# Shared expert spread over a step's gaps, two-slot expert weights, early x, and scan preparation in pieces

**Profiler page.** One profiled execution on the slowest core, in us unless ns is written; L12 is line 12 of the kernel. 1 busy time (PEld: TensorE's weight loads), 2 busy tenths in 40 slices (PEclk: granted clock), 3 DMA queues, 4 the chain that ended last, 5 costly groups with the idle time before them and its releaser, 6 DMA issues. The chain is left out here.

```text
span 2281.3 us, 27354 instructions
## 1 busy us (share of the span) xinstructions
PE 1925.4 (84%) x9178; PEld 1256.2 (55%) x9178; DVE 1410.7 (62%) x2231; ACT 953.3 (42%) x1661; POOL 738.7 (32%) x1085
## 2 busy tenths in 40 slices
PE   6887664998989797798989889699798979789896
PEld 3455343794448454495446556388444746469542
DVE  4766698564563599474554489667365469947411
ACT  1411672461222586262141288155142268436121
POOL 1155166432110056461210036472201016645201
PEclk9989655998999898898999999799899989899898
DMA  5337000000213163211032247210121318310483
GB/s 232 117 123 254 0 1 1 1 2 24 95 72 111 63 225 128 98 33 39 37 116 78 79 150 237 92 38 20 57 93 44 128 48 278 117 66 30 186 316 114
DMA packets 54736, 224.76 MB, mean 99 GB/s; under 512 B 6080, under 2 KB 6080, under 8 KB 46272
## 3 DMA queue, kind: packets, MB, share of 16 engines
q1 hardware_dynamic: 45440, 198.80, 24.8%
q0 software_dynamic: 5120, 16.78, 2.2%
q10 hardware_dynamic: 4032, 7.34, 0.9%
HBM read 183.32 MB, written 39.58 MB: 98 GB/s over the span
## 5 line engine op out<-in xcount | busy, mean ns | idle before, releaser
L1858 POOL TENSOR_TENSOR Y<-Y,HC 128x1024 f32<-128x1024 f32 x120 | 282.9, 2358 | 334.0 <-DVE HC L1284 334.0
L1273 DVE TENSOR_TENSOR_SCAN HS<-DA,ps 128x1024 f32<-128x1024 f32 x128 | 292.5, 2285 | 40.0 <-ACT DA L1636 28.2
L907 PE MATMUL ps<-ring,XBT 128*128 128x512 f32 x384 | 187.3, 601 | 3.8 <-DVE YB L1344 3.7
L1636 ACT ACTIVATE DA<-DL,AN 128x511 f32<-128x511 f32 x256 | 170.3, 714 | 27.6 <-DVE HS L1273 26.3
L1733 ACT ACTIVATE PD<-ps,NMX 128x128 f32<-128x128 f32 (+3 forms) x256 | 134.4, 528 | 93.9 <-DVE NMX L1420 89.5
L1420 DVE TENSOR_REDUCE NMX<-ps 128x1 f32<-128x128 f32 (+3 forms) x256 | 124.8, 489 | 72.5 <-PE ps L769 71.8
L508 PE MATMUL ps<-ring,XNT 128*128 128x512 f32 x384 | 167.4, 595 | 0.9 <-ACT VA L1574 0.9
L787 PE MATMUL ps<-V,PTD 128*128 128x33 f32 x1280 | 163.9, 261 | 0.0
L787 PEld LDWEIGHTS ps<-V,PTD 128*128 128x128 f32 x1280 | 162.5, 192 | 0.0
L623 PE MATMUL ps<-XNH,tern 128*128 128x512 f32 x352 | 145.2, 412 | 13.3 <-DVE tern L1186 7.1
L1773 POOL TENSOR_SCALAR RS<-MV 128x1 f32<-128x1 f32 x64 | 21.9, 342 | 399.8 <-DVE MV L992 399.7
(11 more groups left out here) (230 smaller groups left out, 4007.6 us busy)
## 6 DMA issues: line engine op xcount, KB each, us to landing
ring<-experts_dram SPq DMA_DIRECT2D x48, 1024.0 KB, 5.2
tern<-tern_q SPq DMA_DIRECT2D x33, 768.0 KB, 4.2
ring<-experts_dram SPq DMA_DIRECT2D x48, 512.0 KB, 6.0
RAW<-tern_dram SPq DMA_DIRECT2D x22, 768.0 KB, 4.9
ring<-wqkv_dram SPq DMA_DIRECT2D x4, 3072.0 KB, 10.3
XB<-xg SPq DMA_DIRECT2D x42, 256.0 KB, 5.9
yg<-YB SPq DMA_DIRECT2D x42, 256.0 KB, 5.6
tern_q<-tern SPq DMA_DIRECT2D x11, 768.0 KB, 7.5
```

Source lines behind the costliest of these rows:

```text
L907: last = pe.matmul(ps[:, g_bank(b)], XBT[:, b % 2, k], weights(b)[:, k * C:(k + 1) * C], start=(k == 0), stop=(k == NK - 1), skip_group_ch ...
L1273: v.tensor_tensor_scan(HS[:, q].rearrange("p j t -> p (j t)"), DA[:, q].rearrange("p j t -> p (j t)"), ps[:, 2 * q:2 * q + 2].rearrange("p ...
L1636: s.activation(DA[:, u % 2, jj, 1:T], DL[:, j, 1:T], ACT.Exp, scale=AN[:, j * NS + n:j * NS + n + 1]).then_inc(c_da, 1)
L1858: p.tensor_tensor(y, y, HC[:, q], ALU.add).then_inc(c_y, 1)
```

**Timings so far.**

| what | value |
|---|---|
| median of 3 runs | 2289.65 us |
| the profiled execution, own time | 2283.03 us |
| its span in the trace | 2281.3 us |
| TensorE (PE) busy | 1925.4 us, 84% |
| VectorE (DVE) busy | 1410.7 us, 62% |
| ScalarE (ACT) busy | 953.3 us, 42% |
| GpSimd (POOL) busy | 738.7 us, 32% |
| mean granted TensorE clock | 0.9 |

**Reference program.**

```python
x = x + attention(norm(x))              # 16 heads
x = x + ternary_ffn(norm(x))            # weights quantised to -s, 0, s
# selective scan
xz = norm(x) @ W_xproj.T                # rank 128, then B (16) and C (16)
delta = softplus(xz[:, :128] @ W_dt.T + b_dt)
h = exp(delta * A) * h + delta * B * x  # 16 states per channel, in order of time
y = sum(h * C) + x * D
# last layer: latent attention, then a mixture of experts
x = x + attention_latent(norm(x))
shared = expert(x2, sh_gate, sh_up, sh_down)     # x2 is the normed x
combined = sum over the top 2 of 7 routed experts, w[e] * expert(x2, e)
out = ... + shared + combined
# expert(x) = (silu(x @ wg) * (x @ wu) / 8) @ wd, inner width 256
```

**Modification.** The gate, up and down products of the shared expert are issued in parts before and between other work of the step; its weights stay in one slot of the ring, and the routed experts alternate between the other two. All 14 routed blocks run inside the scan, one unit later each. x of the next batch is loaded after the last use of x in the step. In the scan's preparation, the low-rank product is made in two halves of the tokens, Abs, Exp and Ln run channel block by channel block, the bias moves into the decay's activation, the split of the rows of C goes from VectorE to GpSimd, and the first state's input is made in two halves. The core of the diff:

```diff
         def pe_A(pe, experts):
             if experts:
                 pe_logits(pe)
-                pe_E_up(pe, 0)
-                pe_E_up(pe, 1)
             for i in range(NT):
                 pe_norm(pe, 0, i)
-            if experts:
-                pe_counts(pe)
-                for i in range(NT):
-                    pe_E_down(pe, i)
             for i in range(NT):
                 t_emptied(pe, ("norm", 0, i))
                 if i == 1 and experts:
-                    pe.wait_ge(e_acc, NT)
-                    pe.wait_ge(r_idx, 1)
+                    pe_counts(pe)
                 if i >= 2:
                     pe.wait_ge(rope_parts, 3 * (i - 1))
                     pe.wait_ge(qk_squared, i - 1)
...
                 pe_A_qkv(pe, i, 1).then_inc(qk_done, 1)
             for i in range(NT):
+                if i == 1 and experts:
+                    pe.wait_ge(r_idx, 1)
                 if i >= 2:
                     pe.wait_ge(v_copied, i - 1)
                 pe_A_qkv(pe, i, 2).then_inc(v_done, 1)
                 pe.wait_ge(a_exp, 3 * NP)
                 pe.matmul(ps[:, 7, 0:3], ONES[:], SABS[:], start=True, stop=True).then_inc(thr_sum, 1)
             pe_A_pv(pe, NP - 1)
-            if not experts:
+            if experts:
+                pe.wait_ge(a_exp, 3 * NP)
+                pe_E_part(pe, 0, 0, 0, NK)
+            else:
                 pe.wait_ge(late_loaded, 16)
             pe_project_A(pe)
...
             return 2 * (1 - m % 2)
         def pe_B(pe, experts):
-            for i in range(2, NT):
-                pe_norm(pe, 1, i)
+            if experts:
+                pe_E_part(pe, 0, 1, 0, 2)
+            pe_norm(pe, 1, 2)
+            if experts:
+                pe_E_part(pe, 0, 1, 2, 3)
+            pe_norm(pe, 1, 3)
+            if experts:
+                pe_E_part(pe, 0, 1, 3, NK)
             parts = (XNH, XNL)
             def up(m):
...
         def pe_C_prep(pe, experts):
-            if experts:
-                pe_block_up(pe, 0, 0, NK)
-            for i in range(NT):
-                pe_norm(pe, 2, i)
-            t_emptied(pe, ("norm", 2, NT - 1))
+            def low_rank(h):
+                half = slice(2 * P * h, 2 * P * (h + 1))
+                for k in range(NK):
+                    last = pe.matmul(ps[:, 5, half], wx[:, k], XNT[:, k, half], start=(k == 0), stop=(k == NK - 1),
+                                     skip_group_check=True)
+                last.then_inc(c_dr, 1)
+
+            def expert(n, k0, k1):
+                if experts:
+                    pe_E_part(pe, 1, n, k0, k1)
+
+            pe.wait_ge(b_g, NM)
+            expert(0, 0, NK)
+            pe_norm(pe, 2, 0)
+            expert(1, 0, 1)
+            pe_norm(pe, 2, 1)
+            expert(1, 1, 2)
+            t_emptied(pe, ("norm", 2, 1))
+            pe.wait_ge(x_added, NT + 2)
+            low_rank(0)
+            pe_norm(pe, 2, 2)
+            pe_norm(pe, 2, 3)
+            expert(1, 2, 3)
+            t_emptied(pe, ("norm", 2, 3))
+            pe.wait_ge(c_drs, 1)
+            low_rank(1)
+            expert(1, 3, NK)
             pe.wait_ge(x_added, 2 * NT)
-            for k in range(NK):
-                last = pe.matmul(ps[:, 7], wx[:, k], XNT[:, k], start=(k == 0), stop=(k == NK - 1))
-            last.then_inc(c_dr, 1)
-            for k in range(NK):
-                last = pe.matmul(ps[0:96, 5], wbc[:, k], XNT[:, k], start=(k == 0), stop=(k == NK - 1))
-            last.then_inc(c_bc, 1)
-            if experts:
-                pe_block_t(pe, 0)
-            pe.wait_ge(c_drs, 1)
+            pe.wait_ge(c_drs, 2)
             for j in range(NK):
                 pe.matmul(ps[:, z_bank(j)], wdt[:, tile(j)], DR[:], start=True, stop=True).then_inc(c_z, 1)
-            if experts:
-                pe_block_x(pe, 1)
-                pe_block_down(pe, 0)
-
-            pe.wait_ge(c_rb, 1)
-            for i in range(NT):
-                last = pe.transpose(ps[:, 7, i * 32:(i + 1) * 32], RB[:, tile(i)], ident[0:32, 0:32])
-            last.then_inc(c_bt, 1)
-            if experts:
-                pe_block_up(pe, 1, 0, NK)
-
+            for k in range(NK):
+                last = pe.matmul(ps[0:96, 7], wbc[:, k], XNT[:, k], start=(k == 0), stop=(k == NK - 1))
+            last.then_inc(c_bc, 1)
             for j in range(NK):
                 pe.wait_ge(c_u, j + 1)
                 for i in range(NT):
                     last = pe.transpose(ps[:, z_bank(j), tile(i)], U[:, j, tile(i)], ident)
                 last.then_inc(c_ut, 1)
-            if experts:
-                pe_block_t(pe, 1)
+                if j == 1:
+                    pe.wait_ge(c_rb, 1)
+                    for i in range(NT):
+                        last = pe.transpose(ps[:, 5, i * 32:(i + 1) * 32], RB[0:32, tile(i)], ident[0:32, 0:32])
+                    last.then_inc(c_bt, 1)
...
         def pe_C_b(pe, u):
             n, q = divmod(u, 2)
-            pe.wait_ge(c_ub, NT * (n + 1))
-            if u < 2:
-                pe.wait_ge(c_ut_out, NK)
-            else:
+            pe.wait_ge(c_ub, NT * (n + 2) if u else NT)
+            if u == 0:
+                pe.wait_ge(c_ut_first, 2)
+            elif u > 1:
...
         def pe_C_out(pe, experts):
-            if experts:
-                pe_block_t(pe, NB - 2)
-                pe_block_down(pe, NB - 2)
-                pe_block_t(pe, NB - 1)
             pe.wait_ge(c_yt, NK)
             for i in range(NT):
                 bank = t_bank(pe, ("y", i))
                 for j in range(NK):
                     last = pe.transpose(ps[:, bank, tile(j)], Y[:, j, tile(i)], ident)
                 last.then_inc(t_full, 1)
-                if i == 1 and experts:
-                    pe_block_down(pe, NB - 1)
+            if experts:
+                pe.wait_ge(c_hc, 2 * NS)
+                pe.wait_ge(m_y, NB)
+                pe.wait_ge(m_ht, NB)
+                pe_E_down(pe, 0)
             for i in range(NT):
                 pe_norm(pe, 3, i)
+                if experts and i != 2:
+                    pe_E_down(pe, i + 1 if i < 2 else i)
...
         def w_slots():
-            return 3 if crowded[0] else NR
+            return 2 if crowded[0] else NR
         def weights(b):
             if crowded[0]:
-                return ring[:, b % 3]
+                return ring[:, b % 2]
             n = b % NR
...
+        def pe_E_part(pe, m, n, k0, k1):
+            if m and k0 == 0 and not crowded[0]:
+                pe.wait_ge(e_ge if n else e_g1, m)
+            for k in range(k0, k1):
+                c = (n * NK + k) * EI + m * P
+                last = pe.matmul(ps[:, e_bank(m, n)], ring[:, 2, c:c + P], XET[:, k],
+                                 start=(k == 0), stop=(k == NK - 1))
+            if k1 == NK:
                 last.then_inc(e_up if n else e_gate, 1)
         def pe_E_down(pe, i):
             pe.wait_ge(e_ge, 2)
...
-            pe_C_row(pe, 0)
-            if experts:
-                pe_block_down(pe, 1)
             pe_C_b(pe, 0)
             if experts:
-                pe.wait_ge(m_y, 2)
+                pe.wait_ge(e_ge, 2)
             pe_C_b(pe, 1)
+            pe_C_row(pe, 0)
             for n in range(NS):
-                up = experts and 2 <= n < NB
-                down = experts and 2 <= n - 1 < NB - 2
+                up = experts and 0 <= n - 1 < NB
+                down = experts and 0 <= n - 2 < NB
                 if up:
-                    pe_block_up(pe, n, 0, 2)
-                if experts and 2 <= n + 1 < NB:
-                    pe_block_x(pe, n + 1)
+                    pe_block_up(pe, n - 1, 0, 2)
+                if experts and n < NB:
+                    pe_block_x(pe, n)
                 if n + 1 < NS:
                     pe_C_b(pe, 2 * n + 2)
                 if n:
                     pe_C_row(pe, n)
                 if up:
-                    pe_block_up(pe, n, 2, 3)
+                    pe_block_up(pe, n - 1, 2, 3)
                 if down:
-                    pe_block_t(pe, n - 1)
+                    pe_block_t(pe, n - 2)
                 if up:
-                    pe_block_up(pe, n, 3, NK)
+                    pe_block_up(pe, n - 1, 3, NK)
                 if down:
-                    pe_block_down(pe, n - 1)
+                    pe_block_down(pe, n - 2)
                 if n + 1 < NS:
                     pe_C_b(pe, 2 * n + 3)
...
         def v_A(v, experts):
-            if experts:
-                v_route(v)
-                v_E_gate(v, 0)
-                v_E_up(v, 0)
-                v.wait_ge(x_loaded, 16)
             for i in range(NT + 1):
                 if i < NT:
                     v_stats(v, 0, i, X[:, i])
                 if i:
                     v_normalize(v, 0, i - 1)
-                if i == 2 and experts:
-                    v_E_gate(v, 1)
-                    v_E_up(v, 1)
             if experts:
-                v_slots(v)
-                for i in range(NT):
```

(295 more changed lines are left out.)

91 lines of the change are left out of this document (35 added, 56 removed).

**After the run.** Run time went down by 4.6%.

| what | before | after |
|---|---|---|
| median, same chip | 2287.6 us (4 runs) | 2183.3 us (4 runs, 2178.76 to 2184.36) |
| ratio to before, 95% interval | | 0.9543 [0.9519, 0.9566] |
| span of the profiled execution | 2281.3 us | 2181.3 us |
| mean granted TensorE clock | 0.9 | 0.916 |

The account below looks back on a forecast made before the run. TensorE, 84% busy, was taken to bound the kernel. -19.5 us in each of three later steps and -4 us in the first, about -63 us, with some 4 us per step from the clock, gave 2215 us, range 2175 to 2255.

Parts of the forecast that it names:

- The opening: Start of each later step: shared expert's matmuls leave it, 23.5 us less; routing beside RoPE, 3 us back.
- The first term: Opening of each later step: moving the shared expert's gate, up and down matmuls out saves 23.5 us.
- The second: After the opening's normalisation: VectorE's routing shares the stretch with RoPE, 3 us back in each later step.
- What the products cost in their new place: Stretches where TensorE idles: 3 us put back for down products; filled gaps keep the clock up, some 4 us per step.
- The scan's preparation: First delta product to first scan: from 19.0 to an estimated 13 us, 6 us saved, in the first step too.
- one activation table: Scan preparation: one table, with Abs-Exp-Ln by channel block, counted among the reasons for the 6 us saved.
- The scan: Scan stretch, VectorE over 95% busy: four more blocks' elementwise work (0.83 us each) and a slower start, 4 us back.
- The tail: Behind the scan in each later step: 2 us less.
- The early load of x: Behind the last use of X and before the barrier: 2 us back in each later step.
- The rival: Two ring slots, not three: 14 blocks each wait 2.5 us in the scan, 105 us lost, 2320 us; slower 0.06.
- The sum: -19.5 us per later step, three times, -4 us in the first step: about -63 us; clock some 4 us per step.

**Why the prediction was right in its direction, and too small.**

The main cause of the measured 104 us is the move of the shared expert's products out of the opening of a step into stretches where TensorE idled, and their effect on TensorE's clock there. With the products, and the routing that goes with them, put back at the opening, the kernel took 2269.0 us instead of 2183.3 us: some 86 us of the 104 us. Of these, 61.5 us lie between the logits and the first scores of three steps, and some 17 us between the attention projection and the first delta product, where the clock fell again.

**The opening.** The prediction took 23.5 us out of each opening and gave 3 us back for routing beside RoPE. The traces show 22.6 us out and 2.8 us back. The first term held. The second held in size and not in its cause, which is luck: of the 2.8 us some 1.7 us are TensorE's clock. The opening no longer holds the gate and up products, and the first 16 matmuls of the QKV product, which now come behind the logits and the normalisation, take 8.66 us, where the 64 behind them take 27.71 us, or 6.9 us for 16. The granted clock at their start is 0.50; before the change, and with the products put back at the opening, it is 1.00 from the QKV product to the first scores. Routing itself adds its counts on TensorE, 0.35 us, and a wait of 0.39 us for ScalarE stands in the stretch.

```profile
1042.40:1044.00 1.60, 1.60 (x4) 0.50 0.00 0
1051.33 27.71 PE L513 MATMUL ps<-ring,XNT 128*128 128x512 f32 x64
```

The reading that half of the 16.18 us of gate and up ran at a low clock was wrong, though no term rests on it: the first 5 of 32 matmuls did, 4.4 us, and from 1086 to 1096 us the clock is 1.00.

**What the products cost in their new place: a term mis-sized, with the wrong sign.** The prediction put back 3 us for the down products and let a higher clock return 4 us. Measured, the products cost less than nothing: without the shared expert in the later steps the kernel took 2201.2 us, 18 us more than with it, or 6 us in a step. With only 32 of its matmuls of a step issued again, and nothing reading what they write, it took 2180.1 us. The granted clock shows why. Between the projection and the dense layer, in it, and from it to the first delta product it is 0.91, 0.98 and 0.79 without the matmuls, and 1.00 in all three with them. The levels are 1.2 and 2.4 GHz: behind a wait of 3.89 us the projection's 24 matmuls took 12.26 us before the change, and behind the 8 gate matmuls 10.57 us after it. Without the matmuls the stretch before the dense layer is 1.7 us longer, the dense layer some 2 us and the stretch ahead of the delta product 2.6 us: 19 us in three steps. The Trainium skill, "TensorE: Matmul & The Clock Gate", Part 1, says that activity of the array releases a gate that otherwise passes half of its pulses; the trace agrees, with 12.26 and 10.57 us for the same matmuls. The down products, 7.5 us of TensorE's time, cost little behind the scan: that stretch takes 35.7 us with them and 36.8 us in the kernel without a shared expert.

**The scan's preparation: the step that failed.** The prediction said that it saves 6 us, from 19.0 to 13 us, all of it from the first delta product to the first scan, and as much in the first step. That part saved 3.4 us, from 19.4 to 16.0 us (4.8 us in the first step). What keeps it at 16.0 us is read from the trace alone, as no run tried it. ScalarE makes Abs, Exp and Ln of all four channel blocks, to 1239.2 us, before the first decay. The first state's input is ready at 1242.25 us, but TensorE's program has the transposes of the third and fourth block ahead of it; they wait for VectorE, and TensorE is at the lower clock by then: 8 transposes take 1.92 us, where 8 took 1.04 us at 1236.55 us. An estimate from these rows: without the wait (1.5 us) and at the higher clock (0.9 us) the scan would start 2.4 us earlier.

```profile
1236.55 1.04 PE L694 MATMUL ps<-pack,U 128*128 128x128 f32 x8
...
1240.56 1.69 ACT L1677 ACTIVATE UBE<-UT,BT 128x256 f32<-128x256 f32 x4
1242.85 1.12 PE L694 MATMUL ps<-pack,U 128*128 128x128 f32 x4 [1.13 <-DVE U L1264]
1243.76 1.92 PE L724 MATMUL ps<-pack,UBE 128*128 128x128 f32 x8
```

But the stretch ahead of it, from the dense layer's end to the first delta product, for which the sum had nothing, fell from 21.8 to 13.5 us. The runs give two causes for most of it. The 8 matmuls for the rows of B and C stood ahead of the delta product; put back there alone they make that stretch 3.5 us longer, the step 3.2 us and the kernel 12 us. And the clock: without the shared expert's matmuls between the normalisations the stretch takes 16.0 us instead of 13.5 us. In the timeline of TensorE before the change the low-rank product (of the normalised tokens, ahead of the delta product), behind waits of 1.43, 2.21 and 0.19 us, took 6.40 us for 8 matmuls:

```profile
1288.22 0.66 PE L462 MATMUL ps<-pack,XN 128*128 128x128 f32 x4 [1.43 <-DVE XN L1010]
1291.09 1.12 PE L462 MATMUL ps<-pack,XN 128*128 128x128 f32 x4 [2.21 <-DVE XN L1010]
1292.40 1.11 PE L462 MATMUL ps<-pack,XN 128*128 128x128 f32 x4 [0.19 <-DVE XN L1010]
1294.19 6.40 PE L658 MATMUL ps<-XNT,pack 128*128 128x512 f32 x8 [0.68 <-ACT XNT L1032]
```

After the change its two halves took 1.97 and 1.99 us, and the first ran between the normalisations:

```profile
1220.48 1.02 PE L888 MATMUL ps<-XET,ring 128*128 128x512 f32 x2
...
1223.42 1.97 PE L660 MATMUL ps<-XNT,pack 128*128 128x256 f32 x8
...
1227.00 1.99 PE L660 MATMUL ps<-XNT,pack 128*128 128x256 f32 x8
```

The rest of these 8.3 us, some 2 us, fits the routed block that no longer stands there; no run took that apart.

The prediction also counted on one activation table for the preparation. Of this the traces show that ScalarE's table loads did not become fewer (17 before, 19 after). The one that stood between Exp and Ln, 1.28 us at 1310.49 us, is now made at 1220.22 us, during the normalisations, and the one behind Ln, at 1313.99 us, has moved into the scan:

```profile
1220.22 1.28 ACT L1628 ACT_TABLE_LOAD   x1
```

The Trainium skill, "ScalarE: Activation LUTs", section on table sets, lists Exp and Ln in one set; the trace agrees, with four channel blocks of Abs, Exp and Ln behind that one load.

**The scan.** Predicted 4 us more, measured 1.0 us. VectorE is busy 115.9 us of the 119.0 us against 113.1 us of 118.0 us before: the four blocks more came, as 2.8 us, and 1.8 us of VectorE's waits went.

**The tail, from the scan's end to the first query product.** Predicted 2 us less, measured 0.6 us more in the median step (between -1.0 and +1.7 us). The last routed blocks left it, and the down products came.

**The early load of x.** Predicted 2 us lost in a step; measured 2.0 us more between a step's last copy and the next logits. Loading x at the start of its own step instead took 2176.1 us: the early load brings no gain that can be seen. With the load at the start the stretch from the logits to the QKV product stays at 12.2 us in two steps of three, and takes 14.2 us in the third.

**The rival.** That two slots for the routed experts' weights would starve TensorE in the scan, to 2320 us, did not happen: the stretch is 1.0 us longer with four blocks more, and the only waits of TensorE for transfers in the trace are 6.6 us for gathered rows, in the closing part, and 0.9 us for weights of the dense layer.

**Not in the sum.** The closing part is 5.3 us longer in this profile, with a wait of 5.76 us for the first gathered rows where it was 1.18 us. In the other profiles it took 144.6 us with the products back at the opening, 146.0 us with the rows of B and C ahead of the delta product, 141.9 and 141.4 us in the two kernels that lack the shared expert or all but its unread matmuls in the later steps, and 139.7 us with x loaded late; whether the change or the single execution makes the difference was not tried and stays open.

**The sum.** In a later step the traces give -22.6 + 2.8 - 1.7 - 2.8 - 8.3 - 3.4 + 1.0 + 0.6 + 1.7 = -32.7 us in the median where the prediction had -19.5 us and 4 us of clock. Three such steps give 95 us less, from logits to logits, where the forecast had 70.5 us. The first step, which has no expert layer in either kernel, gives 10 us with its load of x where the forecast had 4 us: the dense layer's end to the first scan fell by 8.6 us there. How much of it is the single execution is open, as the same first step took 523.3 to 527.5 us to its last copy of x2 in four of the profiles. With the closing part's 5.3 us the other way, this makes 25 of the 32 us between 2215 and 2183 us. The other 7 us are in the start: the forecast was counted from a median of 2289.65 us, and the profiled execution took 2283.0 us.

**What to carry to other kernels.**

Matmuls that depend on nothing nearby should stand where TensorE waits in short pieces for another engine, not in a block where it could do other work: here they cost nothing in the gaps, and put back in a block, with the routing, 28 us a step. A gap of TensorE should be priced with the slower matmuls behind it, and read with the granted clock of the stretch that follows. On a chain to the first product of a stage, look at what stands ahead of it in program order without being needed by it.

**What the runs showed of the hardware that was not expected.**

Adding 96 matmuls without a reader made the kernel 21 us faster (2201.2 to 2180.1 us). Before the change the clock fell to 0.50 between the normalisations of the preparation, where TensorE's waits between groups of four transposes were 0.41, 1.43 and 2.21 us:

```profile
1290.00:1292.00 2.00, 0.91 (x4) 0.50 0.02 4
```

At the opening of a step it was 0.50 throughout in the kernel after the change, under the logits and 16 transposes, whose records fill 10.53 of 12.20 us:

```profile
1030.30:1042.50 12.20, 10.53 (x49) 0.50 0.01 3
```
